# A decoder layer on one core: half 1's attention, x2 and the FFN front in another order, and a trigger for GpSimd's silu scaling

## What was changed

On TensorE, `attention_T(1)` and `project(1)` follow `mix(0)` directly; `down_weights_T` moves between the cross transposes; the transposes of the gate and up weights, and those of half 1's x1, come behind; gate(0) waits for the gate weights alone. The half of the mix that is called `mix(1, 1)` moves behind gate(2). On VectorE the rounding of the gate weights is split, with x2 of half 0 and its statistics between the sum and the difference, and z's scales ahead of the up weights. ScalarE follows that order, and forms the scaled z of tile 0, which GpSimd did. In the FFN, gate, `scale_gate` and `silu` run one tile further ahead, and `scale_silu(n)` on GpSimd waits from n = 3 for the difference of tile n - 3. Some PSUM banks change to suit. Cut to its core:

```diff
-        QX_BANKS = [(6, 7), (4, 5)]
+        QX_BANKS = [(0, 1), (4, 5)]
+        DOWN_T_BANKS, WEIGHT_BANKS = (4, 5), [(2, 3), (4, 5)]
...
-                for n in range(h * SEQ, (h + 1) * SEQ):
+                for n in range(max(h * SEQ, 1), (h + 1) * SEQ):
                     gp.tensor_scalar(z_val[:, n, :], dev_sb[:, n, :], z_inv[:, n:n + 1], 1.0,
                                      ALU.mult, ALU.mult).then_inc(z_val_ready, 1)
...
             def scale_silu(n):
+                if n >= 3:
+                    gp.wait_ge(qt_ready, n - 2)
...
             def gate(n):
                 for k in range(2):
                     if n == 0:
-                        pe.wait_ge(x2_ready, 2)
                         pe.wait_ge(qxT_out, 1)
-                        pe.wait_ge(qwT_out, 6)
+                        pe.wait_ge(qwT_out, 4)
...
             def up(n):
+                if n == 0:
+                    pe.wait_ge(qxT_out, 2)
+                    pe.wait_ge(qwT_out, 6)
...
-            for q in range(SEQ):
-                cross_T(q)
+            cross_T(0)
+            cross_T(1)
+            down_weights_T()
+            cross_T(2)
+            cross_T(3)
...
             mix(0, 0)
             mix(0, 1)
             pe.wait_ge(w_row_out, 1)
-            weights_T(0)
-            pe.wait_ge(x2_ready, 2)
-            down_weights_T()
-            pe.wait_ge(qwT_out, 2)
             attention_T(1, (2, 3), 0)
             attention_T(1, (2, 3), 1)
+            pe.wait_ge(qwT_out, 2)
             project(1, 0)
-            pe.wait_ge(qwT_out, 4)
+            project(1, 1)
+            weights_T(0)
+            for u in range(2):
+                residual_T(1, (6, 7), u)
+            pe.wait_ge(x1_out, 4)
             weights_T(1)
-            project(1, 1)
+            pe.wait_ge(x2_ready, 2)
             rounded_T(0, 0, QX_BANKS[0][0])
             rounded_T(0, 1, QX_BANKS[0][1])
             gate(0)
             up(0)
             gate(1)
-            for u in range(2):
-                pe.wait_ge(qxT_out, u + 1)
-                residual_T(1, (6, 7), u)
+            mix(1, 0)
+            up(1)
             gate(2)
-            mix(1, 0)
             mix(1, 1)
-            up(1)
             pe.wait_ge(x2_ready, 4)
             for n in range(1, NT + 1):
-                if n + 2 < NT and n + 2 != SEQ:
-                    gate(n + 2)
+                if n == 1:
+                    gate(3)
+                if 3 <= n and n + 3 < NT:
+                    gate(n + 3)
...
-                    gate(n + 2)
+                    gate(SEQ)
...
                 activations_T(n - 1)
+                if n + 2 == SEQ:
+                    gate(SEQ + 1)
...
             half_T(x1T, 0, (0, 1), x1T_ps, x1T_out)
             act.activation(warm[:, :], ones[:, 0:1], ACT.Silu)
-            gate_up_weights(0)
             down_weights_out(0)
             down_weights_out(1)
+            attention_out(1, 0, 2)
             deviations(0)
-            attention_out(1, 0, 2)
             attention_out(1, 1, 3)
+            x1_out_of_psum(1, 0)
             z_over_scale(0)
+            x1_out_of_psum(1, 1)
+            gate_up_weights(0)
             gate_up_weights(1)
-            x1_out_of_psum(1, 0)
             z_T(0, 0, QX_BANKS[0][0])
+            half_T(x1T, 1, (6, 7), x1T_ps, x1T_out)
             z_T(0, 1, QX_BANKS[0][1])
-            x1_out_of_psum(1, 1)
             silu(0)
-            half_T(x1T, 1, (6, 7), x1T_ps, x1T_out)
             silu(1)
...
-                if 1 <= n and n + 1 < NT:
-                    silu(n + 1)
+                if n + 2 < NT and n in (1, 3, 4, 5):
+                    silu(n + 2)
...
                     t_T(n - 1)
+                if n in (0, 2):
+                    silu(n + 2)
...
-            round_gate()
-
+            gate_sum()
             add_cross(0, 0)
             add_cross(0, 1)
             statistics(2, 0)
+            gate_difference()
+            z_scales(0)
             up_sum(0)
             up_sum(1)
-            z_scales(0)
             up_difference()
             round_z(0)
             statistics(1, 1)
...
             scale_gate(0)
+            scale_gate(1)
             for n in range(NT):
-                if n + 1 < NT:
-                    scale_gate(n + 1)
+                if 3 <= n and n + 2 < NT:
+                    scale_gate(n + 2)
                 activations(n)
...
                 t_maximum(n)
                 if n == 1:
                     add_cross(1, 0)
                     add_cross(1, 1)
                     statistics(2, 1)
+                if n < 2:
+                    scale_gate(n + 2)
                 if n == 2:
                     round_z(1)
...
                 if n >= 1:
                     difference_t(n - 1)
+                if n + 2 == SEQ:
+                    scale_gate(SEQ)
```

More of the change, by code:

```diff
@@ L163, in decoder_layer_kernel @@
         w_row_stored, wsb_in = sem("w_row_stored"), sem("wsb_in")
+        gate_summed, z_val0_ready = sem("gate_summed"), sem("z_val0_ready")
         wproj_ordered = sem("wproj_ordered")
@@ L448, in weights_T @@
                 for c in range(KC):
-                    b = bank[2 * (1 - a) + c][:, :].bitcast(BF16)
+                    b = bank[WEIGHT_BANKS[a][c]][:, :].bitcast(BF16)
                     for t in range(FT):
@@ L460, in down_weights_T @@
                 for u in range(2):
-                    b = bank[u][:, :].bitcast(BF16)
+                    b = bank[DOWN_T_BANKS[u]][:, :].bitcast(BF16)
                     for j in range(3):
@@ L719, in down_weights_out @@
             def down_weights_out(u):
-                act.wait_ge(qwT_ps, 3 + u)
+                act.wait_ge(qwT_ps, 1 + u)
                 copy(qwdT[:, 3 * u:3 * u + 3, :],
-                     bank[u][:, :].bitcast(BF16)[:, 0:3 * HID].rearrange("p (t o) -> p t o", t=3)
+                     bank[DOWN_T_BANKS[u]][:, :].bitcast(BF16)[:, 0:3 * HID].rearrange("p (t o) -> p t o", t=3)
                      ).then_inc(qwT_out, 1)
@@ L762, in gate_up_weights @@
                 for c in range(KC):
-                    act.wait_ge(qwT_ps, 4 * a + c + 1)
-                    copy(qguT[:, c, a, :], bank[2 * (1 - a) + c][:, :].bitcast(BF16)[:, 0:FF]).then_inc(qwT_out, 1)
+                    act.wait_ge(qwT_ps, 2 * a + c + 3)
+                    copy(qguT[:, c, a, :], bank[WEIGHT_BANKS[a][c]][:, :].bitcast(BF16)[:, 0:FF]).then_inc(qwT_out, 1)
             def z_over_scale(h):
@@ L770, in z_over_scale @@
                     magnitude(z_big[:, n, :], dev_sb[:, n, :], z_inv_big[:, n:n + 1]).then_inc(z_big_ready, 1)
+                    if n == 0:
+                        copy(z_val[:, n, :], dev_sb[:, n, :], scale=z_inv[:, n:n + 1]).then_inc(z_val0_ready, 1)
             def z_T(h, part, b):
@@ L1029, in round_fp8, with gate_sum, gate_difference @@
                 v.scalar_tensor_tensor(dst, big, M_LEAST, val, ALU.max, ALU.subtract).then_inc(ready, 1)
-            def round_gate():
+            def gate_sum():
                 dve.wait_ge(w_big_ready, FT)
-                round_fp8(qgu[:, 0, :], wgu_sb[:, 0].rearrange("p t i -> p (t i)"), w_big[:, 0, :], w_round,
-                          w_val_ready, FT)
+                dve.wait_ge(w_val_ready, FT)
+                val = wgu_sb[:, 0].rearrange("p t i -> p (t i)")
+                v.scalar_tensor_tensor(val, w_big[:, 0, :], M_LEAST, val, ALU.max, ALU.add).then_inc(gate_summed, 1)
+            def gate_difference():
+                dve.wait_ge(gate_summed, 1)
+                v.scalar_tensor_tensor(qgu[:, 0, :], w_big[:, 0, :], M_LEAST,
+                                       wgu_sb[:, 0].rearrange("p t i -> p (t i)"),
+                                       ALU.max, ALU.subtract).then_inc(w_round, 1)
             def up_sum(k):
@@ L1074, in round_z @@
                 big = z_big[:, sl, :]
-                dve.wait_ge(z_val_ready, (h + 1) * SEQ)
+                dve.wait_ge(z_val0_ready, 1)
+                dve.wait_ge(z_val_ready, (h + 1) * SEQ - 1)
                 step(v.scalar_tensor_tensor(z_val[:, sl, :], big, M_LEAST, z_val[:, sl, :], ALU.max, ALU.add))
@@ L1197, in _ @@
                     statistics(2, 1)
+                if n < 2:
+                    scale_gate(n + 2)
                 if n == 2:
                     round_z(1)
-                if n >= 1:
+                if n == NT - 1:
+                    t_scales(n)
+                    t_inverse(n)
                     sum_t(n - 1, 0)
-                t_scales(n)
-                if n >= 1:
                     sum_t(n - 1, 1)
-                t_inverse(n)
+                else:
+                    if n >= 1:
+                        sum_t(n - 1, 0)
+                    t_scales(n)
+                    if n >= 1:
+                        sum_t(n - 1, 1)
+                    t_inverse(n)
                 if n >= 1:
                     difference_t(n - 1)
+                if n + 2 == SEQ:
+                    scale_gate(SEQ)
                 if n >= 2:
```

## The program it belongs to

```python
x = x + attn(layernorm(x), w_qkv, w_proj)          # causal over the 4 sequence positions,
                                                   # 16 heads of 16, 4 key/value heads
x = x + xattn(layernorm(x), ctx, Wq, bq, Wk, bk)   # softmax of (ctx Wq)(ctx Wk)^T, 256 x 256 for
                                                   # each position, mixes the rows of layernorm(x)
x = x + ffn(layernorm(x), w_gate, w_up, w_down)    # 256 -> 704 -> 256

def _reorder_quantize_x(x, idx):
    scale = jnp.max(jnp.abs(x)) / (448.0 * 6.0)
    xr = (x / scale)[:, idx]
    scale_x = jnp.max(jnp.abs(xr), axis=1, keepdims=True) / 448.0
    return _fp8(xr / scale_x), scale_x, scale
# in the ffn: qx, and each weight row, are rounded to fp8 with a scale of their own;
# g = gate(qx), u = up(qx), t = silu(g) * u; qt is t rounded in the same way; y = down(qt)
```

## Baseline

| what | value |
|---|---|
| time, median of 3 runs | 133.32 us (132.82 to 135.81) |
| time of the profiled execution | 133.92 us |
| span in its profile | 132.1 us |
| VectorE (DVE) busy | 112.8 us, 85% |
| TensorE (PE) busy | 94.6 us, 72% |
| ScalarE (ACT) busy | 78.0 us, 59% |
| GpSimd (POOL) busy | 66.1 us, 50% |
| chain that ended last | PE 37%, DVE 22%, issue 14%, POOL 11%, ACT 10%, DMA 3% |
| mean granted TensorE clock | 0.858 of full speed |

### One profiled run, no edit

The page is one execution under the profiler, slowest core; times in us unless marked ns, Lnnn a source line. Parts: engine busy times, 40 slices in busy tenths (PEclk is TensorE's granted clock), DMA queues, the critical chain, the costliest instruction groups (busy, mean ns, idle before and its releaser), DMA issues.

```text
span 132.1 us, 1745 instructions
## 1 busy us (share of the span) xinstructions
PE 94.6 (72%) x525; PEld 70.3 (53%) x525; DVE 112.8 (85%) x222; ACT 78.0 (59%) x166; POOL 66.1 (50%) x96
## 2 busy tenths in 40 slices
PE   4748999599999694899994944244659618463980
PEld 4638573489778473799863822131434315132870
DVE  0469699899799999995728799999999999999972
ACT  4057695629469970965743560993596564838650
POOL 6077997876199900049005800777029446283110
PEclk9999999999999999769999999555555995955589
DMA  3999102233000080000000000000000110101012
GB/s 82 267 375 250 40 0 88 71 107 99 0 5 0 2 256 2 5 0 0 0 0 5 0 0 0 0 0 2 0 0 0 40 40 0 45 0 53 29 40 79
DMA packets 6549, 6.54 MB, mean 50 GB/s; under 512 B 1566, under 2 KB 5676, under 8 KB 6540
## 3 DMA queue, kind: packets, MB, share of 16 engines
q1 hardware_dynamic: 5260, 4.99, 12.5%
q0 software_dynamic: 544, 1.44, 3.8%
q10 hardware_dynamic: 736, 0.00, 0.3%
HBM read 5.38 MB, written 1.06 MB: 49 GB/s over the span
## 4 chain that ended last, share of the span: by engine, by line
PE 37%; DVE 22%; issue 14%; POOL 11%; ACT 10%; DMA 3%; SPq 0%; DVEq 0%; ACTq 0%; POOLq 0%
PE bank L411 8%; PE bank L435 5%; POOL wgu_sb L301 5%; ACT w_big L692 4%; PE bank L530 3%; DMA x_sb<-in_x_dram 3%; PE bank L398 3%; DVE t_sb L1100 3%; DVE area L1088 3%; PE bank L483 3%; PE bank L597 3%; PE bank L424 3%; DVE x_sb L1056 3%; DVE t_scale L1112 2%; DVE stats L924 2%
## 5 line engine op out<-in xcount | busy, mean ns | idle before, releaser
L351 POOL TENSOR_TENSOR area<-area,wsb_gu 128x352 f32<-128x352 f32 x16 | 17.2, 1096 | 15.6 <-ACT area L786 15.6
L483 PE MATMUL bank<-qguT,qxT 128*128 128x352 bf16 x64 | 15.5, 391 | 5.2 <-DVE x_sb L1056 3.2
L291 POOL TENSOR_TENSOR rstd<-veps,neg_half 128x4 f32<-128x4 f32 x4 | 4.9, 1237 | 24.4 <-DVE veps L940 24.3
L924 DVE BATCH_NORM_STATS2 stats<-x_sb 128x6 f32<-128x256 f32 x24 | 8.7, 415 | 7.6 <-DMA x_sb<-in_x_dram 4.9
L530 PE MATMUL bank<-qwdT,qtT 128*128 128x256 bf16 x48 | 9.3, 347 | 8.2 <-ACT qtT L689 8.2
L692 ACT ACTIVATE t_big<-t_sb,t_inv 128x704 bf16<-128x704 f32 x8 | 7.0, 880 | 10.9 <-DVE t_inv L1117 10.9
L483 PEld LDWEIGHTS bank<-qguT,qxT 128*128 128x128 bf16 x64 | 7.3, 120 | 10.7 <-DVE x_sb L1056 3.6
L519 PE MATMUL bank<-identb,qt 128*128 128x128 bf16 x48 | 5.5, 273 | 8.6 <-DVE qt L1132 8.5
L411 PE MATMUL bank<-ident,area 128*128 128x128 f32 x80 | 10.9, 304 | 0.0
L530 PEld LDWEIGHTS bank<-qwdT,qtT 128*128 128x128 bf16 x48 | 5.0, 118 | 11.1 <-ACT qtT L689 9.9
L411 PEld LDWEIGHTS bank<-ident,area 128*128 128x128 f32 x80 | 10.8, 220 | 0.1
(11 more groups left out here) (127 smaller groups left out, 256.9 us busy)
## 6 DMA issues: line engine op xcount, KB each, us to landing
out_dram<-x_sb SPq DMA_DIRECT2D x8, 128.0 KB, 1.7
wd_sb<-in_L_ffn_w_down_dram SPq DMA_DIRECT2D x2, 352.0 KB, 6.0
wsb_gu<-scale_rows SPq DMA_DIRECT2D x2, 352.0 KB, 3.7
x_sb<-in_x_dram SPq DMA_DIRECT2D x2, 256.0 KB, 3.8
x_sb<-in_x_dram SPq DMA_DIRECT2D x1, 512.0 KB, 7.2
ctx_sb<-in_ctx_dram SPq DMA_DIRECT2D x1, 512.0 KB, 8.6
wqkv_sb<-n_L_attn_weight_qkv_dram SPq DMA_DIRECT2D x1, 384.0 KB, 5.4
wproj_sb<-_L_attn_weight_proj_dram SPq DMA_DIRECT2D x1, 256.0 KB, 4.5
```

Of the source, the lines that this page charges most:

```text
L351: gp.tensor_tensor(sg[:, n % 2, cols], sg[:, n % 2, cols], wsb_gu[:, 1, cols], ALU.mult).then_inc(sg_scaled, 1)
L483: last = pe.matmul(bank[FFN_BANKS[k][a]][:, 0:FH], qxT[:, n, c, :], qguT[:, c, a, k * FH:(k + 1) * FH], start=(c == 0), stop=(c == KC - 1))
L924: last = v.bn_stats(stats[:, ln, n, :], (x_sb, x1_sb, x2_sb)[ln][:, n, :])
```

## Expected

It took TensorE's and ScalarE's order to bound the kernel up to 67 us, and VectorE, slowed by GpSimd, from about 96 us. Sum: 133.3 - 2.5 (front) - 3.2 (trigger) = 127.6 us, range 124.8 to 131.0 us.

## On the chip

New time over old: 0.954, so faster.

| what | before | changed |
|---|---|---|
| time, median of 4 runs each | 133.07 us | 126.66 us |
| time of the profiled execution | 133.92 us | 126.47 us |
| span in its profile | 132.1 us | 124.7 us |
| VectorE busy | 112.8 us, 85% | 109.4 us, 88% |
| TensorE busy | 94.6 us, 72% | 94.0 us, 75% |

The ratio is 0.954, with a 95% interval of 0.948 to 0.961; the medians of the table differ by 6.4 us. Some executions were slow ones (135.81 us of the four before, 134.55 us of those with the trigger alone, and 133.94 us, the traced one, of those with the attention behind the gate weights), so the ratios and the times of the experiments are of the others alone, by which the kernel before takes 132.82 us and the gain is 6.2 us. These are three rows of the 40 slices of the changed kernel's page, now 3.1 us each.

A forecast was written before the change was run, and what follows sets the result against it.

The forecast's parts named there:

- The attention starts earlier, ScalarE reaches z_big about 2 us earlier, so the 2.00 us of idle time go: Front: attention starts at the end of half 0's mix, some 3.8 us earlier; part of the front's 2.5 us.
- Half 1's sums no longer stand between z and the first gate: Front, VectorE between z and the first gate: half 1's sums leave that place; part of the front's 2.5 us.
- The trigger brings 0.8 us a tile over four tiles: Late tiles: silu scaling ends before t_scale, 1.07 us a tile, 0.8 kept as GpSimd's additions remain; 3.2 us in all.
- The deeper front counts for nothing: FFN run further ahead: takes waits off scale_gate but removes no work; counted as nothing.
- the late sum of 3.2 us: Later stretch, from about 96 us: the trigger's 0.8 us a tile over four tiles, with nothing for depth.
- The rounding of half 1's z gives nothing: Rounding of half 1's z on VectorE: still meets silu scaling, so no gain.
- The way to slower: VectorE waits in tiles 0 to 2, half-clock TensorE limits the last tiles: 136 us; slower by over 2% had chance 0.03.

## Afterwards

### Why the prediction was nearly right in size, and which of its steps failed

The prediction was 127.6 us, and 126.66 us was measured; it put the gain at 5.7 us, and it was 6.4 between the medians, and 6.2 by those behind the ratio of 0.954. The cause of the outcome is two gains, by the traces 3.98 us in the front and 3.00 us in the late tiles; they add up to more than 6.2 us because the traced execution of the kernel before was 1.1 us above the median. The first is the new order of the front, above all half 1's attention ahead of the gate weights; the second is GpSimd's silu scaling and output addition kept off VectorE's operations on SBUF, with the deeper order that makes room for it. With the new front alone the kernel took 130.41 us, 0.979 of the kernel before, and its late tiles, from tile 3's maximum to tile 7's, took the old 23.74 us. With a trigger alone on the old kernel, which holds the silu scaling back until an earlier tile's difference is done, it took 130.16 us, 0.972.

**"The attention starts earlier, ScalarE reaches z_big about 2 us earlier, so the 2.00 us of idle time go": right for the attention and z_big, not for the idle time.** The attention began 4.45 us earlier and ScalarE ended z_big 3.14 us earlier. But z's rounding began only 1.51 us earlier, and VectorE was still idle for 0.93 us ahead of it, now for the z that GpSimd scales. In the kernel before, that scaling had ended 0.25 us ahead of z_big, so it was close to being the limit there already. The prediction gave the front 2.5 us, and the front was worth 3.98 us. Measured from the gate sum, the first `scale_gate` came 3.92 us earlier (17.75 against 21.67 us). With VectorE's order alone put back that distance was 18.16 us and the ratio 0.955; with the attention put behind the gate weights as well it was 21.82 us and the kernel took 130.81 us, 0.984 of the kernel before. So x2 ahead of the gate difference adds 0.4 us, and the rest hangs on the attention's place. How much of it is the place itself is not shown to the tenth, as with the attention put back VectorE also met waits that the kernel before does not have. What x2's early place gains is mostly lost again on GpSimd, which scales three tiles of z in 4.36 us beside the up sums and in 2.89 us without them.

**"Half 1's sums no longer stand between z and the first gate": this step failed.** These sums are the statistics of half 1's x1. VectorE's order has them there in both kernels, and they still take their time (1.40 us for the first part). What went is the wait in front of them: VectorE stood idle for 2.40 us until half 1's x1 had been copied by ScalarE. The prediction read the order wrongly, and that a gain came in that place all the same is luck. It also missed the clock. Before, TensorE was busy for 1.72 of the 3.80 us ahead of the attention, and the granted clock then fell to 0.53 and 0.50 of full speed, the lower of its two levels, for 3.4 us; the attention took 6.31 us. Directly behind the mix it runs at 2.4 GHz and takes 4.63 us, and put back behind the weights it took 6.33 us at a clock of 0.70 and 0.65. The Trainium skill, "TensorE: Matmul & The Clock Gate", Part 1, says that the gate's setting follows how busy the engine has been of late; by that rule the trace agrees.

**"The trigger brings 0.8 us a tile over four tiles": right in kind; the count was wrong.** `t_scale` fell from 0.89 to 0.22 us and the difference from 1.30 to 0.89. The prediction kept 0.8 of these 1.07 us because the additions on GpSimd remain; but it was such an addition that lay beside the difference, and it moved off with the scaling. From one tile's maximum to the next it took 6.04 us before and 4.97 now, the whole 1.07 us less. But the trigger holds only three scalings, those of tiles 5, 6 and 7. Without the trigger the deeper kernel took 129.27 us (ratio 0.967) and its stretch from tile 3's to tile 7's maximum 2.11 us more, 0.96 us in each of the two tiles in which the contention was full, not 3.2 us.

**"The deeper front counts for nothing": this step failed.** From the gate sum to tile 7's maximum the kernel with the front alone took 68.49 us. The trigger added to it in the shallow order took 1.36 us off, the depth without a trigger 0.91 us, and both together 3.00 us. Depth gives the scaling a tile of slack. Without the trigger it begins early enough to miss the difference; with the trigger, it can be put off without a wait, where the shallow order waits 0.32 us in tiles 5 and 6 and 1.08 us in tile 7. So that the late sum of 3.2 us came near 3.00 is luck: a trigger counted too high (3.2 us, where it took 2.09 off the deeper kernel) and a depth counted as nothing (0.91) nearly made up for each other.

**"The rounding of half 1's z gives nothing": right.** Its sum and differences took 1.22 + 2.63 us and take 1.84 + 1.90; GpSimd's scaling of tile 3 still runs beside them.

**Left out of the prediction:** in tile 1 the new order puts silu scaling beside `t_scale` and the difference, where it was not before; 0.22 and 0.89 us became 0.90 and 1.50, a loss of 1.3 us. By tile 3's maximum it had been made up: the kernel with the front alone has the same loss and was 3.98 us ahead there. Some of it came back in tile 0's `t_scale` (0.66 to 0.22 us) and in half 1's `z_step` (0.83 to 0.17). The way to slower, TensorE as the limit of the last tiles at half clock, did not come about: in the late tiles it is VectorE that works without a break, and from tile 4's maximum to tile 5's it took 4.97 us (100.44 to 105.41).

### What to carry to other kernels

Where GpSimd and VectorE work at once, put GpSimd's work beside VectorE's reads of PSUM and its reductions and not beside its operations on SBUF, and count what GpSimd does behind that work as well; a semaphore that merely holds GpSimd back was worth 2 to 3% here, and more where the consumer was a tile away (2.09 against 1.36 us). A long block of TensorE work that is ready is a candidate for the place directly behind other such work, not behind a wait, for its clock as well as for its place: here it took 4.63 in place of 6.31 us. When the engine in front waits for two things, look for what it waits for next before the gain is counted: here VectorE waited 2.40 us for the x1 copy and 2.00 us for z_big, and once z_big came early, GpSimd's scaling of z was the next thing it waited for.

### What the runs showed of the hardware

How much VectorE is slowed beside a two-input operation of GpSimd depends on where its operands lie. The pairs of 128x352 operations with one input in PSUM took 0.94 us with the scaling beside them and without, and the reduction of 128x704 took 0.89 us either way. Of the operations with two inputs in SBUF, slowed ones went from 0.52 to between 0.76 and 0.98 us (sum, 128x352) and from 0.89 to 1.30 or 1.50 us (difference, 128x704), and a `t_scale` of two elements a partition went from 0.22 to 0.89 us. Not each sum is slowed: of the eight in the late stretch of the kernel before, seven took 0.51 or 0.52 us, such as the one at 110.89 us, which lay within the scaling of 110.03 to 112.19 us. What decides that is not shown by any run here. GpSimd's own pair went from 1.82 us, in the stretch that the trigger chose, to between 2.10 and 2.83 in the late tiles without it, and to 2.79 beside the rounding of z. The Trainium skill, "GPSIMD Engine Reference", section 8, Key points, says that GpSimd shares its SBUF interfaces with VectorE, and that they contend with VectorE's instructions in a 2-port mode or with two SBUF inputs; the trace agrees for the differences, for some of the sums only, and for the operations that are spared. That `t_scale` ran in a 2-port mode is not shown by any run here.
